# Linear attention with its four projections as three split products each

## What was changed

The weights, the turned input and the turned output are each split into a rounded half (fp32r, cast by ScalarE) and a rest (VectorE: the original less the rounded half). The four projections then run as `product3`. The weights are split once, at the start of the stage; the input once for each batch in slot 3, ahead of the slot's other VectorE work; the output once for each batch at the end of slot 3. The output product writes the other of the two turning banks of PSUM. The small-head cross attention keeps its fp32 products.

```diff
+            half = lambda name, shape: [ctx.enter_context(nc.sbuf_tensor(f"{tag}_{name}{n}", [P, *shape], F32R)) for n in range(2)]
+            oT = half("oT", [DC, S])
+            xs = half("xs", [DC, S])
+            w_all = half("w", [2048])
...
-            c.wait_weights(pe, tag)
+            if softmax:
+                c.wait_weights(pe, tag)
+            else:
+                pe.wait_ge(w_ready, 2)
...
+                                last = product3(nc, ps_p[:, i * D:(i + 1) * D], [x[:, dc, i * P:(i + 1) * P] for x in xs],
+                                                [w[:, dc, :] for w in ws_v], dc == 0, dc == DC - 1)
...
+                                last = product3(nc, ps_p[:, w * S:(w + 1) * S], [a[:, s // 2, w, dc, :] for a in ws_qk],
+                                                [x[:, dc, :] for x in xs], dc == 0, dc == DC - 1)
...
-                        last = nc.tensor.matmul(ps_t[0][:, i * D:(i + 1) * D], oT[:, dc, i * P:(i + 1) * P],
-                                                w_out[:, dc, :], start=(dc == 0), stop=(dc == DC - 1))
+                        last = product3(nc, ps_t[1][:, i * D:(i + 1) * D], [t[:, dc, i * P:(i + 1) * P] for t in oT],
+                                        [w[:, dc, :] for w in ws_out], dc == 0, dc == DC - 1)
...
+            def rest_x(b):
+                dve.wait_ge(xs_round, b + 1)
+                nc.vector.tensor_tensor(xs[1][:].rearrange("p c s -> p (c s)"), ps_p[:],
+                                        xs[0][:].rearrange("p c s -> p (c s)").bitcast(F32), ALU.subtract).then_inc(xnT_ready, 1)
+
+            def rest_o(b):
+                dve.wait_ge(oT_round, b + 1)
+                nc.vector.tensor_tensor(oT[1][:].rearrange("p c s -> p (c s)"), ps_t[0][:],
+                                        oT[0][:].rearrange("p c s -> p (c s)").bitcast(F32), ALU.subtract).then_inc(oT_ready, 1)
...
                 else:
+                    if s == STEPS - 1 and (not isinstance(b, int) or b + 1 < B):
+                        rest_x(b + 1)
                     if now and s % 2 == 0:
                         low_part(*now)
...
                     if one:
                         fill_v(*one)
+                    if (at := lagged(b, s, B_LAG + 1, STEPS)) and at[1] == STEPS - 1:
+                        rest_o(at[2])
...
             normalise(0)
+            if not softmax:
+                for n in range(2):
+                    at = slice(1024 * n, 1024 * n + 1024)
+                    dve.wait_ge(w_round, n + 1)
+                    nc.vector.tensor_tensor(w_all[1][:, at], w_raw[:, at], w_all[0][:, at].bitcast(F32), ALU.subtract).then_inc(w_ready, 1)
+                rest_x(0)
...
+            if not softmax:
+                for n in range(2):
+                    at = slice(1024 * n, 1024 * n + 1024)
+                    nc.scalar.copy(w_all[0][:, at], w_raw[:, at]).then_inc(w_round, 1)
...
-                nc.scalar.copy(xnT[:].rearrange("p c s -> p (c s)"), ps_p[:]).then_inc(xnT_ready, 1)
+                if softmax:
+                    nc.scalar.copy(xnT[:].rearrange("p c s -> p (c s)"), ps_p[:]).then_inc(xnT_ready, 1)
+                else:
+                    nc.scalar.copy(xs[0][:].rearrange("p c s -> p (c s)"), ps_p[:]).then_inc(xs_round, 1)
...
-                    nc.scalar.copy(oT[:].rearrange("p c s -> p (c s)"), ps_t[0][:]).then_inc(oT_ready, 1)
+                    nc.scalar.copy(oT[0][:].rearrange("p c s -> p (c s)"), ps_t[0][:]).then_inc(oT_round, 1)
```

More of the change, by code:

```diff
@@ L1199, in _, with small_heads @@
                 act.free_register(r)
-def small_heads(nc, c, tag, w_qk, w_v, load_next, softmax, bq=None, bk=None, bv=None, w_out=None):
+def small_heads(nc, c, tag, w_qk, w_v, load_next, softmax, bq=None, bk=None, bv=None, w_raw=None):
+    w_out = w_raw
     STEPS, J, HD, W = 4, 4, 16, 32
@@ L1230, in small_heads @@
         xn = sb("xn", [P, ST, D])
-        xnT = sb("xnT", [P, DC, S])
+        xnT = sb("xnT", [P, DC, S]) if softmax else None
         v_all = sb("v_all", [P, ST, D])
@@ L1249, in small_heads @@
             o_all = sb("o_all", [P, ST, D])
-            oT = sb("oT", [P, DC, S])
+            half = lambda name, shape: [ctx.enter_context(nc.sbuf_tensor(f"{tag}_{name}{n}", [P, *shape], F32R)) for n in range(2)]
+            oT = half("oT", [DC, S])
+            xs = half("xs", [DC, S])
+            w_all = half("w", [2048])
+            ws_qk = [w[:, 0:1024].rearrange("p (t h c m) -> p t h c m", t=2, h=2, c=DC) for w in w_all]
+            ws_v = [w[:, 1024:1536].rearrange("p (c d) -> p c d", c=DC) for w in w_all]
+            ws_out = [w[:, 1536:2048].rearrange("p (c d) -> p c d", c=DC) for w in w_all]
+            w_round = sem("w_round")
+            w_ready = sem("w_ready")
+            xs_round = sem("xs_round")
+            oT_round = sem("oT_round")
         ps_p = ps("ps_p")
@@ L1344, in _ @@
         def _(pe):
-            c.wait_weights(pe, tag)
-            src = ctxT if softmax else xnT
+            if softmax:
+                c.wait_weights(pe, tag)
+            else:
+                pe.wait_ge(w_ready, 2)
             def turn_x(b):
@@ L1369, in project @@
                         for dc in range(DC):
-                            last = nc.tensor.matmul(ps_p[:, i * D:(i + 1) * D], src[:, dc, i * P:(i + 1) * P],
-                                                    w_v[:, dc, :], start=(dc == 0), stop=(dc == DC - 1))
+                            if softmax:
+                                last = nc.tensor.matmul(ps_p[:, i * D:(i + 1) * D], ctxT[:, dc, i * P:(i + 1) * P],
+                                                        w_v[:, dc, :], start=(dc == 0), stop=(dc == DC - 1))
+                            else:
+                                last = product3(nc, ps_p[:, i * D:(i + 1) * D], [x[:, dc, i * P:(i + 1) * P] for x in xs],
+                                                [w[:, dc, :] for w in ws_v], dc == 0, dc == DC - 1)
                     last.then_inc(v_ps, 1)
@@ L1377, in project @@
                         for dc in range(DC):
-                            last = nc.tensor.matmul(ps_p[:, w * S:(w + 1) * S], w_qk[:, s // 2, w, dc, :],
-                                                    (xnT if w == 0 else src)[:, dc, :], start=(dc == 0), stop=(dc == DC - 1))
+                            if softmax:
+                                last = nc.tensor.matmul(ps_p[:, w * S:(w + 1) * S], w_qk[:, s // 2, w, dc, :],
+                                                        (ctxT if w else xnT)[:, dc, :], start=(dc == 0), stop=(dc == DC - 1))
+                            else:
+                                last = product3(nc, ps_p[:, w * S:(w + 1) * S], [a[:, s // 2, w, dc, :] for a in ws_qk],
+                                                [x[:, dc, :] for x in xs], dc == 0, dc == DC - 1)
                     last.then_inc(proj, 1)
@@ L1597, in add_output @@
                 xb = c.x[:, bass.ds(b * ST, ST), :].rearrange("p a d -> p (a d)")
-                nc.vector.tensor_tensor(xb, xb, ps_t[0][:], ALU.add).then_inc(added, 1)
+                nc.vector.tensor_tensor(xb, xb, ps_t[1][:], ALU.add).then_inc(added, 1)
             def new_stats(b):
@@ L2456, in load_val @@
                 pieces["f1"].load(sp, 0, Pieces.STAGES)
-            small_heads(nc, c, "l1", l1_qk, l1_v, load_c1, softmax=False, w_out=l1_out)
+            small_heads(nc, c, "l1", None, None, load_c1, softmax=False, w_raw=small)
             small_heads(nc, c, "c1", c1["qk"], c1["v"], load_val, softmax=True, bq=c1["bq"], bk=c1["bk"], bv=c1["bv"])
```

## The program it belongs to

```python
qkv = jnp.einsum('bld,ed->ble', x, w_qkv)
qkv = qkv.reshape(B, L, 3, H, dh).transpose(2, 0, 3, 1, 4)       # H = 16, dh = 16
q, k, v = (_phi(qkv[0]), _phi(qkv[1]), qkv[2])                    # _phi(x) = elu(x) + 1
...
def step(carry, inp):
    S, z = carry
    q_t, k_t, v_t = inp
    S = S + k_t[..., :, None] * v_t[..., None, :]
    z = z + k_t
    num = jnp.einsum('bhde,bhd->bhe', S, q_t)
    den = jnp.maximum(jnp.sum(z * q_t, axis=-1, keepdims=True), EPS)
    return ((S, z), num / den)
...
return jnp.einsum('bld,ed->ble', out, w_out)
```

## Where the time went without the edit

| What | Before |
|---|---|
| Median of 3 runs | 4053.97 us (4052.62 to 4055.01) |
| The profiled execution: time, span | 4053.33 us, 4051.5 us |
| PE busy | 3628.1 us (90%) |
| DVE busy | 2985.8 us (74%) |
| ACT busy | 2128.6 us (53%) |
| POOL busy | 192.3 us (5%) |
| Linear attention | from 2071 to about 2392 us of the span |
| Granted clock, stretches of 50 us from 2100 to 2350 us | 1.00 of full speed |

### Its profile

One profiled execution on the slowest core, in us unless ns is written; L12 is line 12 of the kernel. 1 busy time (PEld: TensorE's weight loads), 2 busy tenths in 40 slices (PEclk: granted clock), 3 DMA queues, 4 the chain that ended last, 5 costly groups with the idle time before them and its releaser, 6 DMA issues. The chain is left out here.

```text
span 4051.5 us, 93201 instructions
## 1 busy us (share of the span) xinstructions
PE 3628.1 (90%) x28994; PEld 3057.7 (75%) x28994; DVE 2985.8 (74%) x9270; ACT 2128.6 (53%) x6632; POOL 192.3 (5%) x254
## 2 busy tenths in 40 slices
PE   6999999899999997099548879998799999999998
PEld 5888888688888887089436656665688888888887
DVE  5666666677777775556568868888888888888886
ACT  5777777677777773145213337776433333333333
POOL 0000000000000000611430000000000000000000
PEclk9999999899999996599879989999899999999999
DMA  2000000100000002522210000000200000000000
GB/s 96 0 0 0 0 0 0 58 11 10 11 15 10 10 6 99 171 72 77 78 52 0 0 19 21 19 17 16 93 13 13 10 10 13 8 10 13 10 11 9
DMA packets 56111, 109.74 MB, mean 27 GB/s; under 512 B 8368, under 2 KB 27184, under 8 KB 55728
## 3 DMA queue, kind: packets, MB, share of 16 engines
q1 hardware_dynamic: 46656, 80.72, 6.3%
q0 software_dynamic: 8464, 26.22, 2.0%
q10 hardware_dynamic: 864, 1.19, 0.1%
HBM read 72.46 MB, written 35.65 MB: 27 GB/s over the span
## 5 line engine op out<-in xcount | busy, mean ns | idle before, releaser
L637 ACT ACTIVATE c_pr<-c_sm,c_nmx 128x256 f32<-128x256 f32 x512 | 254.6, 499 | 153.6 <-DVE c_nmx L483 153.6
L2248 ACT CAST f_zgT<-f_ps_g 128x512 fp32r<-128x512 f32 x256 | 150.9, 590 | 319.7 <-PE f_ps_g L1977 319.7
L127 PE MATMUL f_ps_out<-f_out_rounded,f_zgT 128*128 128x256 f32 x1024 | 309.7, 302 | 0.0
L128 PE MATMUL f_ps_out<-f_out_rest,f_zgT 128*128 128x256 f32 x1024 | 287.9, 281 | 0.0
L129 PE MATMUL f_ps_out<-f_out_rounded,f_zgT 128*128 128x256 f32 x1024 | 287.6, 281 | 0.0
L637 ACT ACTIVATE a_pr<-a_sm,a_nmx 128x128 f32<-128x128 f32 (+1 forms) x512 | 227.1, 444 | 107.0 <-DVE a_nmx L483 107.0
L483 DVE CUSTOM_DVE_ANT_0 a_sm<-a_ps_s,causal 128x128 f32<-128x128 f32 (+1 forms) x512 | 152.6, 354 | 165.9 <-PE a_ps_s L369 165.9
L2097 DVE TENSOR_REDUCE f_v<-f_gv 128x64 f32<-128x512 f32 x256 | 269.3, 1052 | 0.4
L1700 ACT ACTIVATE c_pr<-c_ps_s,c_nmx 128x256 f32<-128x256 f32 x512 | 214.3, 500 | 89.7 <-DVE c_nmx L1551 89.7
L483 DVE CUSTOM_DVE_ANT_0 c_sm<-c_ps_s,c_mask 128x256 f32<-128x256 f32 x512 | 186.8, 421 | 92.1 <-PE c_ps_s L369 90.5
L2088 DVE TENSOR_TENSOR f_gv<-f_ps_v,f_gm_step 128x512 f32<-128x512 f32 x256 | 175.5, 686 | 97.9 <-PE f_ps_v L129 86.4
(11 more groups left out here) (368 smaller groups left out, 11309.3 us busy)
## 6 DMA issues: line engine op xcount, KB each, us to landing
f_slot_rows<-f_run POOLq DMA_DIRECT2D x1, 9216.0 KB, 34.9
f_rows<-f_slot_rows SPq DMA_DIRECT2D x72, 128.0 KB, 2.1
f_slot_out<-f_y SPq DMA_DIRECT2D x72, 128.0 KB, 1.9
c_ctx_stage<-in_ctxT SPq DMA_DIRECT2D x32, 256.0 KB, 2.8
small<-in_f_w SPq DMA_DIRECT2D x16, 512.0 KB, 3.9
x_sb<-in_x SPq DMA_DIRECT2D x8, 512.0 KB, 8.4
small<-in_c_w SPq DMA_DIRECT2D x8, 512.0 KB, 3.9
c_mask_stage<-in_mask SPq DMA_DIRECT2D x16, 256.0 KB, 3.0
```

Of the source, the lines that this page charges most:

```text
L127: nc.tensor.matmul(out, sh, mh, start=start, stop=False, **kw)
L128: nc.tensor.matmul(out, sh, ml, start=False, stop=False, **kw)
L637: last = nc.scalar.activation(pr[:, r, i, 0:n], sm[:, j, i, 0:n], ACT.Exp, bias=nmx[:, j, i:i + 1], scale=-1.0, accum_out=sums[:, r, i:i + 1])
```

## A guess before measuring

Neither engine alone was taken as the bound, but a loop of VectorE and TensorE taking turns. Fifteen batches add 10 to 13 us, the start about 3, partly given back: 11 to 16 more, 4,067 us, range 4,056 to 4,078.

## Measured

Change in run time: +0.72%.

The changed kernel takes 4081.85 us (median of 4 runs, 4079.95 to 4084.92), against 4053.3 us of the kernel before (4 runs, 4050.83 to 4055.01): ratio 1.0072, 95% interval 1.0054 to 1.0089. It is 28.6 us slower. The profiled execution took 4084.92 us, span 4082.9 us.

The account below looks back on a forecast made before the run.

Parts of the forecast that it names:

- TensorE's part of the loop: Linear attention: output product and value projection run back to back while VectorE waits 2.25 us; cheaper products save 0.4 us a batch.
- The loop: Linear attention, each batch: VectorE works almost without pause through three of four slots, then waits for TensorE's output product and value projection.
- 0.7 to 0.85 us more a batch: Linear attention loop: growth from added subtractions less cheaper products; over fifteen batches 10 to 13 us.
- The subtractions: VectorE's part of the loop: two subtractions of 0.62 to 0.69 us add 1.25 to 1.4 a batch, less some 0.15 of waits.
- The saving of the products: TensorE's blocks: twelve split products take 1.53 us against 1.72 for four fp32 products, 0.2 a block, 0.4 a batch.
- The gain of the query and key blocks: Linear attention: these blocks run while VectorE is behind, so their gain from cheaper products is lost.
- The start: Ahead of the first turn: splitting the weights, then the first input subtraction, about 3 us, some given back by cheaper products.
- The way to the other side: Larger VectorE waits absorb both subtractions, four blocks save 0.2 us each every batch: 4,044 us; faster by over 0.2%, chance 0.07.

## Looking back

### Why the prediction was right in direction and wrong in size

The forecast was 4,067 us, 10 to 16 us slower. The kernel became 28.6 us slower, 4,082.

The main cause, and the step that failed: the prediction took TensorE's part of the loop at full clock. It counted 0.2 us saved in each block of products, "at full clock", and never asked whether the clock would hold. It didn't. With the change TensorE waits 2.6 us for VectorE ahead of the value products in slot 0, where it waited 1.5 us. Late in that wait or just after it the granted clock drops to half in most batches. The output product comes right then, and behind it the value projection. They are the part of the loop in which VectorE waits for TensorE, and at half clock their products start every 0.21 us in place of 0.12. In one and the same trace of the changed kernel, batches that kept the clock took 20.0 us, those with a mean of 0.92 took 21.3 to 21.5 us, and those with 0.85 took 22.7 to 22.8 us. With extra products that only keep TensorE busy in that wait, the clock stayed at 1.00, a batch took 19.55 us in place of 20.67, and the kernel took 4,069.5 us in place of 4,081.9. So some 12 us of the 28.6 are the clock by the medians; in the profiled executions, where fifteen batches lose 1.12 us each, it is 17 us of 31. The other 14 to 16 us are the two subtractions, less what the cheaper products give back, and the start.

The loop was read rightly. VectorE works through three slots, TensorE has the output product and value projection to itself, and what either adds there counts in full. At full clock the prediction had 0.7 to 0.85 us more a batch. The run that held the clock measured 0.81 in the mean (19.55 against 18.74) and 0.87 in the later batches (20.04 against 19.17), and came to 4,069 us, inside the range given. That the sum fits so well is partly luck, as two of its terms were off and nearly cancel.

The subtractions were put at 1.1 to 1.25 us a batch with what they fill taken off. With whole products and the clock held they cost 1.38 us in the mean and 1.45 in the later batches. A part of that is a new wait of 0.29 us ahead of the subtraction from the turned output, as VectorE now gets there before ScalarE's cast is done; another 0.14 is VectorE's longer idle time ahead of its first row of slot 0 (0.41 in place of 0.27), which the changed kernel and every run made from it have. The prediction saw only waits that would be filled.

The saving of the products was put at 0.2 us a block, 0.4 a batch. That set twelve split products which began with a slow first one (0.23 us to the next, where the others take 0.12) against whole products that followed others of their kind (0.215 us a pass from the first on). In the place itself output product and value projection took 3.56 us as whole and 2.97 us as split products at full clock: 0.59 us, or 0.3 a block. With the subtractions in both, the loop gained 0.58 (20.62 to 20.04). Against the kernel before, split products alone gained 0.45 (19.17 to 18.72), as VectorE's 0.14 us of longer idle time take some back.

The gain of the query and key blocks was called lost, since they run while VectorE is behind. It is worse than lost: finishing them earlier lengthens TensorE's wait. With split products and no subtraction after the first batch, the wait was 1.93 us in place of 1.49, 0.30 of it by the cheaper block; the clock fell to a mean of 0.94, and the kernel took 4,058.4 us where with extra products in the wait, and so at full clock, it took 4,048.4. So both halves of the change lengthen the wait that costs the clock, and with either alone the clock falls.

The start, where the weights are split, was put at 3 us with some given back. In the profiled executions the first cast of the turned input came 5.0 us after the stage's first activation, against 2.8 us before, and the first subtraction adds 0.69: 2.8 us, near what was said.

The way to the other side, an end at 4,044 us with all waits larger than read and four blocks saved in every batch, was never near. The best that split products gave, with no subtractions and the clock held, is 4,048.4 us (0.9992, interval 0.9982 to 1.0002), which can't be told from the kernel before.

### What to carry to other kernels

Where two engines take turns in a loop, time added to one is idle time of the other, and if the other is TensorE, that idle time may have a second price: read the granted clock of the stretch and where the longest wait stands, and ask what the products right behind it cost at half clock. Cheaper products off the path can lose time in the same way, by lengthening the wait. Extra products that nothing reads, put into the wait, are a quick test of how much of a slowdown is the clock. So is a list of single rounds with the granted clock of each: rounds that kept the clock are a comparison that needs no further run.

### What the runs showed of the hardware

In this loop, waits of TensorE of at most 1.52 us left the granted clock at 1.00 for all of 240 us; waits of 1.9 us in slot 0 (2.2 in the first of these batches) brought it down to a mean of 0.94. The length of the wait alone doesn't decide: with waits of 1.9, of 2.3 and of 2.6 us the clock fell in nine of twelve batches each, and in the other three it held although the wait was as long (2.64 us ahead of the value products at 2155.19 us).

The fall comes late. In one batch of the changed kernel TensorE stood idle from about 2239.6 to 2242.2 us at a granted clock of 1.00, was granted half soon after its work had begun again, and got full speed back at about 2246 us. In another it stood idle from about 2172.6 to 2175.2 us, and half was granted in the last part of the wait:

```profile
2174.00:2175.00 1.00, 0.00 (x0) 0.00 (x0) 0.93 (x5) 0.58 (x1) 0.00 (x0) 0.74 0.00 0
2175.00:2176.00 1.00, 0.77 (x8) 0.46 (x12) 1.00 (x3) 0.05 (x1) 0.00 (x0) 0.50 0.00 0
```

So the price is paid by the products behind the wait. It isn't paid alike in every batch: in the batch from 2255.3 us on the wait was 2.64 us again, but the value products already ran slow and the output products were back at full speed after six of twelve.

```profile
2263.74 1.51 PE L1447 MATMUL l_ps_z<-l_wT,l_vp 128*32 128x256 f32 x16 [2.64 <-DVE l_o_all L1617]
2265.18 0.58 PE L127 MATMUL l_ps_t<-l_w,l_oT 128*128 128x256 f32 x1
...
2266.42 0.38 PE L129 MATMUL l_ps_t<-l_w,l_oT 128*128 128x256 f32 x1
2266.63 0.28 PE L127 MATMUL l_ps_t<-l_w,l_oT 128*128 128x256 f32 x1
2266.76 0.28 PE L128 MATMUL l_ps_t<-l_w,l_oT 128*128 128x256 f32 x1
```

This is a timeline of the kernel after: from start to start 0.21 us, and from 2266.63 us on 0.12 to 0.13.
